# A four-layer graph network: closings of node groups divided into steps between gather turns, and self edges of the last layer taken from SBUF

### What is the reference?

```python
h = relu(layernorm(x)); x = x + cosine_attention(h, src, dst)
h = relu(layernorm(x)); x = x + gat2(gat1(h))      # each: softmax over edges, bias, layer norm, elu
h = relu(layernorm(x)); x = x + gcn(h)             # relu(sum of norm * (h @ W)[src] + b)
h = relu(layernorm(x)); x = x + relation(h)
# relation: gate = sigmoid(concat(h[dst], h[src]) @ r[type])
#           score = sum(a * leaky_relu(concat(h[dst], h[src]) @ Wa.T + b)), softmax over a node's edges
#           leaky_relu(concat(h, sum of softmax * gate * h[src]) @ lin.T + b)
```

### Which lines change?

The closing functions are cut into steps, and the outer loop over groups writes out the first turns of a group (five in GAT, six in GCN) with a step of the group before it between two of them; the rest of the group's turns stay in an inner loop. In GAT: divide, turn, scale, turn, elu (in GAT2 with the second variance), turn, renorm, turn, turn, finish. In GCN: sums, turn, scale, three turns, first half of the self edges, turn, second half, turn, own_edges. ACT's order follows. The last group's steps run at the end of the pass without turns between. After waits on ACT's and DVE's results stands an increment of a tick semaphore.

The last layer's self edges: PE's second sweep, its weights `w_loop`, its PSUM tiles and semaphores are gone. ACT keeps the rows of all 14 blocks of a group in SBUF (before: 7 buffers in turn), and DVE adds source rows and own rows of seven blocks at once (`own_half`), choosing the type's gate with predicated copies.

```diff
+def norm_variance(nc, ch, x, h, sq, st, shape, var_ready):
+def norm_scale(nc, ch, h, sq, st, shape):
...
-            eng.value_load(lists.row_i[0:1, 9, bass.ds(g + 1, 1)], min_val=1, max_val=CHUNKS // RING - 2))
+            eng.value_load(lists.row_i[0:1, 9, bass.ds(g + 1, 1)], min_val=GROUP * LEAST // RING, max_val=CHUNKS // RING - 2))
...
+            with dve.Fori(1, TURNS) as g:
                 t0, t1 = group_turns(dve, lists, g)
+                divide(g - 1)
+                turn(t0)
+                scale(g - 1)
+                turn(t0 + 1)
+                elu(g - 1)
+                turn(t0 + 2)
+                renorm(g - 1)
+                turn(t0 + 3)
+                turn(t0 + 4)
+                finish(g - 1)
                 one_block(nc, dve)
-                with dve.Fori(t0, t1) as i:
+                with dve.Fori(t0 + 5, t1) as i:
                     turn(i)
-            group(0)
-            close(0)
-            with dve.Fori(1, TURNS) as g:
-                group(g)
-                finish(g - 1)
-                close(g)
+            divide(TURNS - 1)
+            scale(TURNS - 1)
+            elu(TURNS - 1)
+            renorm(TURNS - 1)
             finish(TURNS - 1)
...
+            def deviation(g, norm):
+                act.wait_ge(var_ready, g * NORMS + norm)
+                act.sem_inc(r.tick, 1)
                 nc.scalar.activation(st[:, 2, :], st[:, 1, :], ACT.Sqrt).then_inc(std_ready, 1)
...
+            def own_half(g, half):
+                js = slice(half * HALF, (half + 1) * HALF)
+                dve.sem_clear(close_step)
+                ch = Chain(dve, close_step)
+                dve.wait_ge(taken, g * GROUP + ((half + 1) * HALF + 2))
+                dve.sem_inc(r.tick, 1)
+                tt = nc.vector.tensor_tensor
+                ch.add(tt(score[:, :, :], rows[:, js, 0, 0:D], own[:, js, 0:D], ALU.add))
+                ch.add(nc.vector.tensor_copy(of_type[:, :, :],
+                                             k.loop_type[:, bass.ds(g * GROUP + half * HALF, HALF), :]))
+                ch.link(tt(gate[:, js, :], rows[:, js, 0, AW:AW + D], own[:, js, AW:AW + D], ALU.add))
+                ch.add(nc.vector.scalar_tensor_tensor(out=score[:, :, :], in0=score[:, :, :], scalar=0.0,
+                                                      in1=bc(k.att_a99[:, :].unsqueeze(1), [P, HALF, D]),
+                                                      op0=ALU.max, op1=ALU.mult))
+                for t in range(1, TYPES):
+                    ch.link(tt(logit[:, :, :], rows[:, js, t, AW:AW + D],
+                               own[:, js, AW + t * D:AW + (t + 1) * D], ALU.add))
+                    ch.link(nc.vector.copy_predicated(gate[:, js, :],
+                                                      bc(of_type[:, :, t].unsqueeze(2), [P, HALF, D]).bitcast(I32),
+                                                      logit[:, :, :]))
+                ch.link(nc.vector.tensor_reduce(own_e[:, js], score[:, :, :], AX, ALU.add))
+                ch.link(tt(own_e[:, js], own_e[:, js], rows[:, js, 0, D], ALU.add))
+                ch.link(tt(own_e[:, js], own_e[:, js], own[:, js, D], ALU.add))
...
-                for j in range(GROUP):
-                    z = j % 2
-                    dve.wait_ge(loop_made, g * GROUP + j + 1)
...
+            with dve.Fori(1, TURNS) as g:
                 t0, t1 = group_turns(dve, lists, g)
+                sums(g - 1)
+                turn(t0)
+                scale(g - 1)
+                turn(t0 + 1)
+                turn(t0 + 2)
+                turn(t0 + 3)
+                own_half(g - 1, 0)
+                turn(t0 + 4)
+                own_half(g - 1, 1)
+                dve.sem_inc(gate_ready, 1)
+                turn(t0 + 5)
+                own_edges(g - 1)
                 one_block(nc, dve)
-                with dve.Fori(t0, t1) as i:
+                with dve.Fori(t0 + 6, t1) as i:
                     turn(i)
...
-                    for j in range(GROUP):
-                        y, z = j % 2, j % 2
-                        pe.wait_ge(loop_used, g * GROUP + j + 1)
-                        nc.tensor.matmul(p_f[z][:, :], hT[y * D:(y + 1) * D, j // 2, :], k.w_loop[y * D:(y + 1) * D, :],
-                                         start=True, stop=False)
```

More of the change, by code:

```diff
@@ L1507, in turn, with divide @@
                 dve.wait_ge(e_ready, i * RING + RING)
-            def close(g):
+            tt, tsc = nc.vector.tensor_tensor, nc.vector.tensor_scalar
+            flat = lambda t: t.rearrange("p b d -> p (b d)")
+            wide = lambda j: bc(st[:, j, :].unsqueeze(2), full)
+            vec = lambda t: bc(t[:, :].unsqueeze(1), full)
+            def divide(g):
                 blocks = bass.ds(g * GROUP, GROUP)
@@ L1534, in close, with elu @@
                 tt(Y[:, :, :], Y[:, :, :], vec(after.shift), ALU.add).then_inc(y_ready, 1)
+            def elu(g):
+                blocks = bass.ds(g * GROUP, GROUP)
+                dve.sem_clear(close_step)
+                ch = Chain(dve, close_step)
                 dve.wait_ge(ex_ready, g + 1)
+                dve.sem_inc(r.tick, 1)
                 ch.link(nc.vector.scalar_tensor_tensor(out=flat(Y[:, :, :]), in0=flat(ex[:, :, :]), scalar=1.0,
@@ L1543, in close, with renorm @@
                                                            in1=flat(xb), op0=ALU.add, op1=ALU.add))
-                    relu_norm(nc, dve, ch, xb, hg[:, :, :], sq[:, :, :], st, full, var_ready, std_ready,
-                              g * NORMS + 2)
-                dve.sem_inc(h_ready, 1)
+                    norm_variance(nc, ch, xb, hg[:, :, :], sq[:, :, :], st, full, var_ready)
+            def renorm(g):
+                if after.x is not None:
+                    dve.sem_clear(close_step)
+                    ch = Chain(dve, close_step)
+                    dve.wait_ge(std_ready, g * NORMS + 2)
+                    dve.sem_inc(r.tick, 1)
+                    norm_scale(nc, ch, hg[:, :, :], sq[:, :, :], st, full)
+                    dve.sem_inc(h_ready, 1)
             def finish(g):
@@ L1617, in _ @@
             else:
-                def group(g):
+                t0, t1 = group_turns(act, lists, 0)
+                with act.Fori(t0, t1) as i:
+                    turn(i)
+                with act.Fori(1, TURNS) as g:
                     t0, t1 = group_turns(act, lists, g)
-                    with act.Fori(t0, t1) as i:
-                        turn(i)
[L1623 to L1628, removed]
+                    deviation(g - 1, 1)
+                    turn(t0)
+                    both_sides(g - 1)
+                    turn(t0 + 1)
+                    if NORMS == 2:
+                        deviation(g - 1, 2)
+                    turn(t0 + 2)
+                    turn(t0 + 3)
+                    turned_rows(g - 1)
+                    turn(t0 + 4)
+                    store(g - 1)
+                    with act.Fori(t0 + 5, t1) as i:
+                        turn(i)
+                deviation(TURNS - 1, 1)
+                both_sides(TURNS - 1)
+                if NORMS == 2:
+                    deviation(TURNS - 1, 2)
+                turned_rows(TURNS - 1)
                 store(TURNS - 1)
@@ L1663, in gcn_edges @@
             x, h, dis, bias, last_state, last_top = after
-            logit, score = m.sb("logit", [P, TYPES, D]), m.sb("score", [P, D])
-            gate, tanh = m.sb("gate", [P, GROUP, D]), m.sb("tanh", [P, GROUP, D])
+            logit, score = m.sb("logit", [P, HALF, D]), m.sb("score", [P, HALF, D])
+            of_type = m.sb("of_type", [P, HALF, TYPES])
             own_e, half_loop = m.sb("own_e", [P, GROUP]), m.sb("half_loop", [P, GROUP])
-            p_f = [m.ps(f"p_f{j}", [P, OROW]) for j in range(2)]
-            loop_made, loop_used = m.sem("loop_made"), m.sem("loop_used")
             gate_ready, tanh_ready = m.sem("gate_ready"), m.sem("tanh_ready")
@@ L1671, in gcn_edges @@
             Y, sq, hg = m.sb("Y", full), m.sb("sq", full), m.sb("hg", full)
+            gate, tanh = Y, sq
             st = m.sb("st", [P, 4, GROUP])
@@ L1676, in gcn_edges @@
             p_w = [m.ps(f"p_w{j}", [P, OROW]) for j in range(2)]
-            rows = [m.sb(f"rows{j}", [P, TYPES, RROW]) for j in range(HELD)]
-            own = [m.sb(f"own{j}", [P, OROW]) for j in range(HELD)]
+            rows, own = m.sb("rows", [P, GROUP, TYPES, RROW]), m.sb("own", [P, GROUP, OROW])
             close_step, var_ready, std_ready = m.sem("close_step"), m.sem("var_ready"), m.sem("std_ready")
@@ L1681, in gcn_edges @@
             made, taken = m.sem("made"), m.sem("taken")
-            out = [m.sem(f"out{j}") for j in range(HELD)]
+            out = [m.sem(f"out{j}") for j in range(GROUP)]
         block = ctx.enter_context(nc.Block())
@@ L1718, in _, with sums @@
                 return
-            def close(g):
+            def sums(g):
                 blocks = bass.ds(g * GROUP, GROUP)
@@ L1732, in close, with scale @@
```

(46 more changed lines are left out.)

73 lines of the change are left out of this document (30 added, 43 removed).

### What did one profiled run look like?

The page is one execution under the profiler, slowest core; times in us unless marked ns, Lnnn a source line. Parts: engine busy times, 40 slices in busy tenths (PEclk is TensorE's granted clock), DMA queues, the critical chain, the costliest instruction groups (busy, mean ns, idle before and its releaser), DMA issues. The chain is left out here.

```text
span 13330.8 us, 107772 instructions
## 1 busy us (share of the span) xinstructions
PE 2243.3 (17%) x7664; PEld 1456.1 (11%) x7664; DVE 6297.5 (47%) x21149; ACT 1706.1 (13%) x5627; POOL 8506.9 (64%) x8805
## 2 busy tenths in 40 slices
PE   8730000000000000000000000012222233333334
PEld 6620000000000000000000000001111112222223
DVE  9992333333344444444444444312222237777765
ACT  0000000000001000000011111000000014444443
POOL 0017466677656767776767777676666647777775
PEclk9755555555555555555555555555555555555555
DMA  0001233333311222222111111122222224444442
GB/s 10 0 14 39 28 27 27 26 29 28 27 21 29 32 33 33 33 33 31 26 25 27 27 27 27 26 49 47 47 47 48 48 52 107 108 107 107 107 101 64
DMA packets 1006418, 574.69 MB, mean 43 GB/s; under 512 B 757826, under 2 KB 855635, under 8 KB 1005953
## 3 DMA queue, kind: packets, MB, share of 16 engines
q0 software_dynamic: 307520, 409.04, 18.8%
q1 hardware_dynamic: 587723, 101.69, 4.7%
q10 hardware_dynamic: 111088, 63.12, 1.6%
HBM read 485.71 MB, written 87.37 MB: 43 GB/s over the span
## 5 line engine op out<-in xcount | busy, mean ns | idle before, releaser
L973 POOL DMA_INDIRECT got<-gat_tab,list x3280 | 3113.8, 949 | 1323.4 <-issue 970.7
L973 POOL DMA_INDIRECT got<-rel_tab,list x1640 | 1648.0, 1005 | 709.3 <-issue 448.4
L973 POOL DMA_INDIRECT got<-gcn_tab,list x1640 | 1548.5, 944 | 740.6 <-issue 495.7
L973 POOL DMA_INDIRECT got<-h_tab,list x1640 | 1567.9, 956 | 676.1 <-issue 492.4
L1709 DVE TENSOR_REDUCE chunk_sum<-got 128x64 f32<-128x256 f32 (+1 forms) x436 | 239.7, 550 | 1577.2 <-DMA got<-gcn_tab,list 1492.7
L1059 DVE TENSOR_TENSOR prod<-got,h 128x256 f32<-128x256 f32 (+1 forms) x436 | 179.6, 412 | 1309.2 <-DMA got<-h_tab,list 1203.5
L1641 PE MATMUL p_t<-ident,hg 128*128 128x128 f32 x98 | 24.6, 429 | 4436.6 <-DVEq L1546 4436.6
L1446 DVE COPY e<-top 128x4 f32 (+1 forms) x872 | 189.3, 217 | 1224.1 <-DMA got<-gat_tab,list 966.6
L535 POOL DMA_INDIRECT info_tab<-info,rank_i x98 | 125.4, 1279 | 977.1 <-DVEq L512 947.5
L2204 PE MATMUL p_gate<-got,ident 128*128 128x256 f32 (+1 forms) x872 | 510.3, 689 | 1382.8 <-DVE gate L2041 1382.8
L1588 ACT ACTIVATE p<-e 128x20 f32<-128x20 f32 (+3 forms) x872 | 185.4, 213 | 3719.1 <-DVE e L1465 3536.9
(11 more groups left out here) (436 smaller groups left out, 8709.3 us busy)
## 6 DMA issues: line engine op xcount, KB each, us to landing
own<-own_tab SPq DMA_DIRECT2D x436, 160.5 KB, 2.4
got<-gat_tab,list POOLq DMA_INDIRECT x3280
rel_tab<-rows ACTq DMA_DIRECT2D x98, 386.0 KB, 2.9
got<-h_tab,list POOLq DMA_INDIRECT x1640
got<-gcn_tab,list POOLq DMA_INDIRECT x1640
got<-rel_tab,list POOLq DMA_INDIRECT x1640
own_tab<-own ACTq DMA_DIRECT2D x98, 160.5 KB, 3.4
chunks_src<-rows_src SPq DMA_DIRECT2D x480, 4.5 KB
```

Source lines behind the costliest of these rows:

```text
L973: pool.indirect_dma_start(r.got[:, q, j, :], None, table, at(r.lists[s][:, c, j:j + 1]))\
```

### How fast was the old version?

| | us |
|---|---|
| median of 3 runs | 13329.96 (13327.62 to 13337.75) |
| profiled execution | 13332.53 |
| its span, first to last instruction | 13330.8 |
| GpSimd busy | 8506.9 |
| VectorE busy | 6297.5 |
| TensorE busy | 2243.3 |
| ScalarE busy | 1706.1 |

### What was expected?

GpSimd's gathers bound the kernel, standing still during VectorE's closings. From 13332.5 us, 361.5 (standstills) + 52 + 4 (ends) - 8 (gathers) - 2.5 (jumps) = 407 us gain, forecast 12925 us after a noise-sized adjustment; range 12895 to 13005.

### What happened to the run time?

Change in run time: -2.7%.

The changed kernel takes 12965.76 us (median of 4 runs, 12962.94 to 12970.29) against 13328.79 us for the kernel before in the same comparison (4 runs, 13324.47 to 13337.75). The ratio is 0.9727, with a 95% interval of 0.9710 to 0.9744: a gain of 363 us between the medians. The forecast had a gain of 407 us and a time of 12925.

A forecast was written before the change was run, and what follows sets the result against it.

The forecast's parts named there:

- The standstill: GpSimd's list waits beyond the ordinary 0.3 us in GAT1, GAT2 and GCN: 379.5 us, of which 361.5 would go.
- GAT1's boundary: Between groups in GAT1, the path to the next turn takes 13.0 us against 10.85 allowed, so 2.2 us remains.
- A half of the self edges: In GCN, seven blocks' self edges in one step between turns: 7.3 us, hidden within the 13.6 us allowed.
- The GCN end: At the GCN pass's end, 31.3 us from the group before and 20.6 from the tail: 52 us of 134.4 go.
- GAT1's end: At GAT1's end, the last finish no longer waits 8.45 us for the previous group's store: 4 us gained.
- rival 3: Code fetch: each of 18 jumps back waits 3.16 us for code, giving 12979 us; chance 0.08, its second case 0.02.
- its second case: Each of six turn copies also starts cold; at 14 us a fetch 13573 us, slower than before; chance 0.02.
- the allowance: Time from VectorE's turn end to its next turn that costs GpSimd nothing: GAT1 10.85, GAT2 12.7, GCN 13.6 us.
- rival 1: At group boundaries, a first step later by 3 to 6 us from slower register work in unrolled turns: 13015 us; chance 0.11.
- gathers: GAT closings now running wholly beside GpSimd lengthen its row gathers: 8 us cost, bounds 0 and 20.
- Rival 2: GpSimd slower over the whole passes, gathers at 1005 ns as beside the relation pass: 271 us, 13197 us; chance 0.03.
- Rival 4: List waits have another cause than VectorE, so only the ends gain, 56 us: 13277 us; chance 0.01.

The follow-up runs named there:

- the kernel with both edits: Changed kernel with VectorE's outer loop over groups in GAT and GCN written out and the first step cut in two: 12902.15 us, ratio 0.9688 to the kernel before.
- the straight loop: Changed kernel with VectorE's outer loop over groups in GAT and GCN written out, so no step follows a jump back: 12907.45 us, ratio 0.9692 to the kernel before.

### Why was the forecast right in kind and 41 us too low?

**What held.** The standstill came from DVE's closing in one piece: it went where the closing was divided, and in the kernel with both edits it went altogether. What is left without the jump's wait was foreseen: GAT1's boundary leaves 2.25 us, where the prediction had 2.2 over the ordinary 0.3, and GAT2 and GCN leave nothing over the ordinary, where it had 0.8 and nothing. In GAT1 two errors cancel in this: in the straight loop the path to the next turn takes 1.55 + 8.03 + 1.85 = 11.4 us, not 13.0, and what POOL bears there is 11.4 - 1.95 = 9.5, not 10.85. A half of the self edges takes 10543.91 to 10550.81, 6.9 us against 7.3. (The bounds given for it are added up wrongly: with the four small instructions and the joints they are 5.3 and 12.0 us, not 5.9 and 10.9, and at 12.0 a half would have cost 1.2 us.) The GCN end came out at 81.57 us (the prediction had 82), with both of its parts: 31.2 us for the group before (31.3 forecast) and 21.7 for the tail (20.6). GAT1's end gained 4.6 us (4 taken), GAT2's 1.1 (0 taken).

**What failed: the jump back.** The prediction took 0.2 us at 12 boundaries, from the row that straight new code ran without a stall. That row could not bear the price of a jump: it had been read on code that follows on what ran before. The measured price is 2.7 to 3.8 us at 15 jumps (a body run six times has five jumps back, so ten in GAT and 15 in all, not 12 and 18), near the 3.16 us that the prediction kept as its upper bound and gave to rival 3 with a chance of 0.08. Of rival 3 the first mechanism was right, and its 12979 us is 13 above the result, though it counts three jumps too many and lets each reach POOL in full; its second case, each copy of the turn cold, did not happen, as the straight loop shows. The price reaches POOL as far as the first step behind the jump leaves nothing of the allowance. In GAT1 all of it does: the wait is 5.8 us instead of 2.3. In GAT2 it is 3.0 to 3.5, and in GCN, where the prediction had 0.5 us to spare, 1.3 to 2.6. The result lies within the stated range because that range took in rival 3 and half of rival 1; the sum had no such term.

The Trainium skill (Runtime: NRT & Kernel Launch, Instruction fetch mechanics) says that a taken branch to a page outside the prefetched window waits for that page, while code in sequence is fetched ahead. The trace agrees on both: 2.7 to 3.8 us behind the jump back, with a packet of code moved in each of these waits, and no such wait in the loop written out. The size comes from the trace alone; the page has no price.

**The sum again,** on the spans:

| term | forecast, us | measured, us |
|---|---|---|
| standstills that go, less the jump's cost | 361.5 - 2.5 = 359 | 379.5 - 52.6 = 326.9 |
| ends of GCN, GAT1, GAT2 | 52 + 4 + 0 | 52.8 + 4.6 + 1.1 |
| gathers | -8 | -17.6 |
| sum | 407 | 367.8 of 369.6 |

The second term that was mis-sized is the gathers: GAT's cost 10.3 us more (3113.8 to 3124.1, forecast 8), but GCN's cost 13.1 more (1548.5 to 1561.6), which the prediction left out, though there too the steps now run beside POOL. The relation pass gives 5.8 back, but in the later run of the same kernel it gives nothing (1650.7 us), so that is scatter. Of the 39 us between 407 and 368, 32 are at the boundaries and 10 the gathers, less 2.5 at the ends. The 32 are net: without the jump 12.3 us stay, where the forecast had 18, so the jump takes 40.3 in this profile (34.0 in the later one) against the 2.5 forecast.

**The other rivals.** Rival 1 (a longer boundary from slower register work in the written-out turns) foresaw the right place: DVE's idle "issue" is ahead of the step. That sign doesn't tell it from rival 3, whose jump stands there too. Its cause falls with the straight loop, in which the same written-out turns run and the wait is gone. Rival 2 falls, with gathers of 952 ns. Rival 4 falls with the earlier trace rows's standstills gone.

### What carries over to other kernels?

When work is moved off a critical engine by writing out more turns in a loop, price the loop's jump back anew: how long the body was before says nothing of it, and the place right behind the jump is the worst one for the longest step. Read what a boundary allows (turn end to next turn, less the standstill) and sum jump, register loads and step against it; a loop written out or the step cut in two is worth trying where the sum lies over it. Where steps are moved beside an engine that issues gathers, count the lengthening of these for every pass that gets such steps.

### What was not expected of the hardware?

A jump back over five or six written-out turns took 2.7 to 3.8 us on VectorE instead of 0.21 to 0.28, with one packet of code moved in each wait, while the same code six times in a straight line showed no such wait. The packets of code went from 71 to 169 with the jump, and to 139 in the straight line. In the kernel before, with the jump alone lengthened, the time rose by 41 us. GpSimd's gathers in the GCN pass rose from 944 to 952 ns when VectorE's closing steps came to lie beside them, with single ones of up to 1.8 us; by which operation stays open.
